# Attention and FFN sandwich: matmuls in column pieces, a new fill, and the next group's projections at other places in the step

## The chip, the cores and the metric

One core of one Trainium2 chip. The time is device microseconds of one launch; lower is better. Everything is float32.

## The reference

The input is 16 sequences of 256 rows with 128 features. Two blocks follow each other, each `x + layernorm(block(layernorm(x)))`, the layernorms without scale.

```python
q = phi(x @ Wq.T + bq); k = phi(x @ Wk.T + bk)     # phi = elu + 1, 16 heads of 8 features
v = x @ Wv.T + bv
# per head, in chunks of 128 rows, with S and z carried from chunk to chunk
scores = where(mask, q @ k.T, 0)
num = scores @ v + q @ S
den = sum(q * (cumsum(k) + z))
S, z = S + k.T @ v, z + sum(k)
attn = (num / den) @ Wo.T + bo
# FFN: h = layernorm(x) * gamma + beta; w1 and w2 from int32 with scales
ffn = x + 0.5 * (silu(h @ w1 + b1) @ w2 + b2)
```

## The kernel before, in words

The 4096 rows are 8 groups of 512 (four tiles of 128 rows, that is two sequences). Each engine runs a list of calls written out by hand, in order; semaphores join the lists. `scores(G, c)`, `numerators(G, c)` and `mask_scores(G, c)` mean tile c of group G. A fill brings groups 0 and 1 through the first part of the attention; then comes a loop over n = 1 to 6 (line 1187 for TensorE, 879 for VectorE, 643 for ScalarE, 457 for GpSimd), and a tail finishes group 7. One step n works on three groups at once: scores, numerators and output projection of group n, the projections, denominators and state of group n + 1, the first FFN matmul (`fc1`, line 1092) of group n - 1 and the second (`fc2`, line 1114) of group n - 2.

The parts that the change touches:

- **Denominators.** GpSimd multiplies q by the running sum of k (line 421). TensorE multiplies each tile, as the stationary operand, by `headsel`, a 128x16 matrix that picks heads (line 977), into 64 columns of `bank_c`. VectorE inverts them (line 765), ScalarE repeats each value 8 times into `rden_wide` (line 543), TensorE transposes that (line 984) and ScalarE copies it to `rdT` (line 550), by which VectorE scales the numerators (line 778).
- **State.** `transpose_k` (line 988) makes k of the even tiles row-major; ScalarE copies it to `ktok` (line 555); `accumulate_state` (line 1000) makes the full 128x128 product for each of two sequences, and VectorE keeps the diagonal blocks (line 770). The odd tiles' numerators start with a matmul by that state (line 1055).
- **Column pieces, as they already stand.** The other numerator matmuls (lines 1060 and 1065) have 32-column stationary tiles, one for each quarter of the 128 output partitions. The scores (lines 1032 and 1038) use pieces of 32 rows and 64 columns.
- **Next group.** GpSimd's `scale_x` makes the layernorm factors, ScalarE's `normalise_x` (line 494) applies them, TensorE transposes (line 940) and projects (lines 948, 959, 965). In the step before the change, `normalise_x(n + 1)` opens ScalarE's list and `transpose_x(n + 1)` stands behind both halves of `fc2`.
- **PSUM.** `bank_s` (four banks) holds the scores in three quarters of each bank; `bank_a` takes turns between q, fc1, k's transpose, state and fc2; `bank_b` between x's transpose, v and fc1; `bank_c` between k, denominators, the inverse, z's transpose and the output projection. Most waits of TensorE are on the engine that empties such a bank.
- **Fill.** VectorE zeroes both `vpad` buffers (lines 841, 842) and prepares w1 (lines 829, 831, 835) between the first groups' work; GpSimd makes the causal mask ahead of the first layernorm.

## Time and profile before

| | |
|---|---|
| median of 3 runs | 209.55 us (209.28 to 210.97) |
| the profiled execution | 209.48 us, span 207.8 us from its first to its last instruction |
| busy share of the span | TensorE matmul 91%, VectorE 76%, ScalarE 62%, GpSimd 56% |
| granted TensorE clock, mean | 0.987 |

PE is TensorE's matmuls, PEld its weight loads, DVE VectorE, ACT ScalarE, POOL GpSimd. A float32 matmul is two records. Matmuls overlap, so what a group of them costs is read from its start to the start of the next group. In a timeline row the columns are start, duration, engine, line, operation, operands, count, and in brackets the idle time before it and what ended that.

### The profile page before, as it was taken

How to read it: one execution, taken by the hardware profiler on the slowest of the kernel's cores; microseconds unless marked ns; L12 is line 12 of the kernel's file. 1: busy time of each engine (PE TensorE's matmuls, PEld its weight loads, DVE VectorE, ACT ScalarE, POOL GpSimd, SP SyncE). 2: the span in 40 equal slices, each digit the busy share in tenths (PEclk: the TensorE clock that was granted, in tenths of full speed). 3: DMA queues.
4: the chain of work that ended last, by engine and by line, in shares of the span. 5: the costliest groups of instructions: out<-in, count | busy, mean ns of one | idle time of the engine just before them, and what ended most of it. 6: DMA issues, size and time to landing. Idle time of an engine off the chain costs nothing.

```text
span 207.8 us, 7974 instructions
## 1 busy us (share of the span) xinstructions
PE 188.1 (91%) x3320; PEld 136.5 (66%) x3320; DVE 158.2 (76%) x382; ACT 129.6 (62%) x306; POOL 116.0 (56%) x210
## 2 busy tenths in 40 slices
PE   5779999868999999999999999999999999998970
PEld 4635777644687657966687667765786658765870
DVE  6789896996698877978697959887797857958132
ACT  3568596377472996379664987199636961335740
POOL 7330550259154288348855487438935684586853
PEclk9999999997999999999999999999999999999998
DMA  4891000000000001000010001000010001000102
GB/s 133 199 277 52 3 6 3 3 0 3 0 5 3 3 0 55 3 3 2 3 54 3 0 3 55 0 3 3 13 42 5 3 3 50 5 3 3 50 9 92
DMA packets 8073, 6.01 MB, mean 29 GB/s; under 512 B 347, under 2 KB 7014, under 8 KB 8038
## 3 DMA queue, kind: packets, MB, share of 16 engines
q1 hardware_dynamic: 8016, 5.51, 9.6%
q8 instruction: 26, 0.43, 0.8%
q14 instruction: 9, 0.07, 0.1%
q10 hardware_dynamic: 22, 0.01, 0.0%
HBM read 3.41 MB, written 2.10 MB: 27 GB/s over the span
## 4 chain that ended last, share of the span: by engine, by line
PE 42%; ACT 21%; DVE 17%; issue 10%; POOL 7%; POOLq 0%; DVEq 0%; ACTq 0%
PE bank_a L1123 10%; PE bank_b L1111 4%; DVE sm L722 4%; ACT sq_scrap L585 4%; PE bank_c L1080 3%; ACT z L563 3%; PE bank_c L948 3%; PE bank_s L1038 3%; PE bank_o L1065 3%; PE bank_s L1032 3%; PE bank_o L1060 2%; PE bank_a L1007 2%; PE bank_c L984 2%; ACT hT L569 2%; PE bank_a L1111 2%
## 5 line engine op out<-in xcount | busy, mean ns | idle before, releaser
L722 DVE TENSOR_TENSOR sm<-bank_s,causal 128x1536 f32<-128x1536 f32 x32 | 55.9, 1747 | 6.6 <-PE bank_s L1038 6.6
L1123 PE MATMUL bank_a<-w2c,act_h 128*128 128x128 f32 x224 | 28.6, 281 | 0.8 <-ACT act_h L577 0.8
L1123 PEld LDWEIGHTS bank_a<-w2c,act_h 128*128 128x128 f32 x224 | 26.1, 191 | 4.8 <-DVE state L770 1.9
L421 POOL TENSOR_TENSOR qkcum<-qT,kcum 128x512 f32<-128x512 f32 x8 | 10.2, 1281 | 30.1 <-issue 17.8
L1038 PE MATMUL bank_s<-qm,kT 32*64 32x256 f32 x512 | 20.4, 374 | 0.0
L1065 PE MATMUL bank_o<-sm,vpad 128*32 128x64 f32 x1024 | 20.2, 219 | 0.0
L408 POOL TENSOR_SCALAR tr<-t,r_t,nb_t 128x128 f32<-128x128 f32 x32 | 17.4, 556 | 0.4 <-POOL nb_t L401 0.2
L1111 PE MATMUL bank_a<-hT,w1c 128*128 128x512 f32 x28 | 16.0, 656 | 1.7 <-ACT hT L569 1.7
L506 ACT ACTIVATE xnT<-bank_b 128x512 f32<-128x512 f32 x7 | 4.2, 597 | 21.3 <-PE bank_b L940 21.3
L577 ACT ACTIVATE act_h<-bank_b,b1c 128x512 f32<-128x512 f32 (+1 forms) x16 | 10.5, 659 | 11.0 <-PE bank_b L1111 11.0
L1111 PE MATMUL bank_b<-hT,w1c 128*128 128x512 f32 (+1 forms) x32 | 17.1, 618 | 0.0
L1032 PE MATMUL bank_s<-qm,kT 32*64 32x128 f32 x512 | 15.2, 293 | 1.7 <-DVE kT L730 0.9
L1065 PEld LDWEIGHTS bank_o<-sm,vpad 128*32 128x32 f32 x1024 | 16.7, 110 | 0.0
L563 ACT ACTIVATE z<-t,r_t 128x128 f32<-128x128 f32 x32 | 10.3, 394 | 9.7 <-POOL r_t L388 9.7
L1060 PE MATMUL bank_o<-sm,vtwo 128*32 128x64 f32 x512 | 13.8, 225 | 0.0
L385 POOL TENSOR_SCALAR ve_t<-mv_t 128x4 f32<-128x4 f32 (+1 forms) x9 | 2.1, 234 | 19.7 <-DVE mv_t L696 19.7
L1060 PEld LDWEIGHTS bank_o<-sm,vtwo 128*32 128x32 f32 x512 | 8.6, 109 | 4.8 <-issue 2.2
L778 DVE TENSOR_TENSOR oT<-bank_o,rdT 128x512 f32<-128x512 f32 (+1 forms) x9 | 5.7, 631 | 7.7 <-PE bank_o L1065 7.6
L577 ACT ACTIVATE act_h<-bank_a,b1c 128x512 f32<-128x512 f32 x14 | 9.5, 676 | 3.1 <-PE bank_a L1111 3.1
L585 ACT ACTIVATE sq_scrap<-u 128x128 f32<-128x128 f32 x32 | 9.4, 300 | 2.8 <-DVE u L814 2.8
L977 PEld LDWEIGHTS bank_c<-headsel,qkcum 128*128 128x128 f32 x64 | 8.8, 202 | 3.5 <-issue 3.4
L511 ACT ACTIVATE k_exp<-bank_c,cols 128x512 f32<-128x512 f32 x8 | 5.5, 689 | 8.9 <-PE bank_c L948 8.9
(147 smaller groups left out, 459.6 us busy)
## 6 DMA issues: line engine op xcount, KB each, us to landing
y<-o_sb SPq DMA_DIRECT2D x7, 256.0 KB, 2.3
x_all<-L_attn_x SPq DMA_DIRECT2D x3, 256.0 KB, 2.8
q_sb<-L_ffn_fc_q SPq DMA_DIRECT2D x2, 256.0 KB, 4.6
s_row<-L_ffn_fc_scales SPq DMA_DIRECT2D x2, 256.0 KB, 7.2
y<-o_sb SPq DMA_DIRECT2D x2, 128.0 KB, 1.8
w_raw<-L_attn_Wk SPq DMA_DIRECT2D x1, 64.0 KB, 2.4
w_raw<-L_attn_Wq SPq DMA_DIRECT2D x1, 64.0 KB, 2.4
w_raw<-L_attn_Wv SPq DMA_DIRECT2D x1, 64.0 KB, 2.2
```

The source lines that it names most:

```text
L408: last = nc.gpsimd.tensor_scalar(tr[:, late(U), c, :], t[U % 4][:, c, :], r_t[:, 0, c:c + 1], nb_t[:, c:c + 1], ALU.mult, ALU.add)
L421: nc.gpsimd.tensor_tensor(qkcum[:], qT[G % 2][:], kcum[:], ALU.mult).then_inc(qkcum_ready, 1)
L563: last = nc.scalar.activation(z[:, c, :], t[U % 4][:, c, :], ACT.Copy, scale=r_t[:, 1, c:c + 1])
L577: nc.scalar.activation(act_h[:, i, span(U)], fc1_bank(U, i)[:, span(U)], ACT.Silu, bias=b1c[:, i:i + 1]).then_inc(act_ready, 1)
L585: last = nc.scalar.activation(sq_scrap[:, late(U), c, :], u[:, late(U), c, :], ACT.Square, scale=float(D) ** -0.5, accum_out=ss_u[:, late( ...
L722: nc.vector.tensor_tensor(sm[c % 2][:].rearrange("p g b q -> p g (b q)"), bank_s[:].rearrange("p (g j) q -> p g (j q)", g=QUADS)[:, :, 0:B ...
L1032: nc.tensor.matmul(banks[h * HP:(h + 1) * HP, g, 0:2 * HP], kT[G % 2][rows, c * P:c * P + HP], qm[G % 2][rows, c, 2 * h:2 * h + 2, 0:HP], ...
L1038: last = nc.tensor.matmul(banks[h * HP:(h + 1) * HP, g, 2 * HP:BLOCKS * HP], kT[G % 2][rows, c * P + h * HP:c * P + (h + 1) * HP], qm[G % ...
L1060: nc.tensor.matmul(bank_o[32 * g:32 * g + 32, c * P:c * P + HP], slot(vtwo[:, G % 2, :], i, c, g), sm[c % 2][:, g, i, :], start=i == 0 and ...
L1065: last = nc.tensor.matmul(bank_o[32 * g:32 * g + 32, c * P + HP:(c + 1) * P], slot(vpad[G % 2][:], j, c, g), sm[c % 2][:, g, 2 + j, :], st ...
L1111: nc.tensor.matmul(fc1_bank(U, i)[:, span(U)], w1c[:, tile(i)], hT[:, span(U)], start=True, stop=True).then_inc(fc1_in_psum, 1)
L1123: last = nc.tensor.matmul(fc2_bank(U)[:, tile(c)], act_h[:, i, tile(c)], w2c[:, i, :], start=i == 0, stop=i == FB - 1)
```

## The change

The denominators are computed with the operands exchanged: two copies of `headsel` (32 columns of `headsel8`) are stationary and each tile of q times summed k is streamed, into one quarter of `bank_c`'s partitions per tile. The reciprocal runs over 128x128 in place of 128x64. ScalarE's `widen_rden` and the transpose go; TensorE's new `widen_rden` multiplies by `headrow` (32 rows by 64 columns, eight pieces) into the unused fourth quarter of `bank_s`, at the head of the next step, and `rdT` is copied from there. The state is summed in eight 32-column pieces (64 columns of `bank_a` for group 0, of `bank_b` after) and VectorE multiplies it in two operations; the odd numerators' state matmul becomes four pieces. In the step, `normalise_x` moves a step ahead, between two `silu`; `transpose_x` and `project_k` move into and ahead of `fc2`, `project_q` ahead of the odd numerators; `phi_k` moves ahead of `second_residual`. In the fill, w1 goes to GpSimd, one `vpad` half each to ScalarE and GpSimd, the causal mask behind the first layernorm, group 0's residual ahead of the loop. At the end, `last_output(LAST - 1)` moves behind both last `second_residual`. The waits that follow from the banks' new uses change along.

```diff
             scale_x(0)
+            masks()
             scale_x(1)
+            nc.gpsimd.memset(vpad[1][:, JH * STEP // 2:], 0.0).then_inc(zeros1_ready, 1)
+            setup_w1()
...
-                if n >= 2:
+                if n == 1:
+                    scale_x(3)
+                else:
                     rstd_u(n - 2)
                     output(n - 2)
-                if n + 2 < NG:
-                    scale_x(n + 2)
+                if n + 3 < NG:
+                    scale_x(n + 3)
...
             def rdT_out(G):
                 act.wait_ge(rdT_in_psum, G + 1)
+                act.wait_ge(sm_ready, 4 if G == 0 else 4 * G + 2)
                 once(act, oT_ready, G - 2)
-                nc.scalar.activation(rdT[G % 2][:], bank_c[:], ACT.Copy).then_inc(rdT_ready, 1)
+                nc.scalar.activation(rdT[G % 2][:].rearrange("p (c q) -> p c q", q=P),
+                                     bank_s[:].rearrange("p (c j) q -> p c j q", c=TILES)[:, :, JH - 1, :],
+                                     ACT.Copy).then_inc(rdT_ready, 1)
...
             xT_out(0)
...
+            nc.scalar.activation(vpad[1][:, 0:JH * STEP // 2], ones[:, 0:1].to_broadcast([P, JH * STEP // 2]), ACT.Copy,
+                                 scale=0.0).then_inc(zeros1_ready, 1)
...
-            widen_rden(0)
-            rdT_out(0)
-            setup_w2()
...
+            rdT_out(0)
+            normalise_x(2)
             ktok_out(1)
-            rdT_out(1)
-            normalise_x(2)
+            setup_w2()
...
             for n in range(1, LAST):
-                if n >= 2:
-                    normalise_x(n + 1)
                 xT_out(n + 1)
+                if n == 1:
+                    rdT_out(n)
                 k_out(n + 1)
                 if n >= 2:
-                    normalise_t(n - 1)
+                    rdT_out(n)
+                normalise_t(n - 1)
                 q_out(n + 1)
                 v_out(n + 1)
-                if n == 1:
-                    normalise_t(n - 1)
                 hT_out(n - 1)
-                qm_out(n + 1, 0, 0)
+                for j in range(2 if n == 1 else 1):
+                    qm_out(n + 1, j, 0)
                 use_silu()
                 silu(n - 1, 0)
                 silu(n - 1, 1)
                 if n >= 2:
                     squares_u(n - 2)
-                widen_rden(n + 1)
                 silu(n - 1, 2)
-                rdT_out(n + 1)
+                if n + 1 < LAST:
+                    normalise_x(n + 2)
                 silu(n - 1, 3)
                 ktok_out(n + 1)
                 if n + 1 < LAST:
                     use_exp()
+            rdT_out(LAST)
             normalise_t(LAST - 1)
             squares_u(LAST - 2)
...
             def invert_den(G):
                 dve.wait_ge(den_in_psum, G + 1)
-                once(dve, rden_wide_ready, G - 1)
-                nc.vector.reciprocal(rden[:], bank_c[:, 0:TILES * H]).then_inc(rden_ready, 1)
+                once(dve, rdT_in_psum, G - 1)
+                nc.vector.reciprocal(rden[:], bank_c[:, 0:P]).then_inc(rden_ready, 1)
             def state_out(G):
                 dve.wait_ge(state_in_psum, G + 1)
                 fourth(dve, num_in_psum, G - 2, 3)
-                nc.vector.tensor_tensor(state[G % 2][:], bank_a[:, 2 * D:4 * D].rearrange("p (b f) -> p b f", b=2),
-                                        blockdiag[:, None, :].to_broadcast([P, 2, D]), ALU.mult).then_inc(state_ready, 1)
+                for b in range(2):
+                    last = nc.vector.tensor_tensor(state[G % 2][:, b, :].rearrange("p (g f) -> p g f", g=QUADS),
+                                                   state_part(G, b)[:, None, :].to_broadcast([P, QUADS, JH * DH]),
+                                                   blockdiag[:].rearrange("p (g f) -> p g f", g=QUADS), ALU.mult)
+                last.then_inc(state_ready, 1)
...
             nc.vector.memset(vpad[0][:], 0.0).then_inc(zeros_ready, 1)
-            nc.vector.memset(vpad[1][:], 0.0).then_inc(zeros_ready, 1)
...
+            nc.vector.tensor_copy(headsel8[:], headsel[:, None, :].to_broadcast([P, 2 * TILES, H])).then_inc(headsel8_ready, 1)
...
-            setup_w1()
             normalise_x(1)
-            setup_w1g()
...
             cumulate_k(0)
             mask_scores(0, 1)
-            invert_den(0)
-            state_out(0)
             phi_k(1)
             phi_q(1)
+            state_out(0)
+            invert_den(0)
             mask_scores(0, 2)
             cumulate_k(1)
+            mask_scores(0, 3)
             stats_x(2)
-            mask_scores(0, 3)
+            invert_den(1)
+            scale_o(0)
+            mask_scores(1, 0)
             setup_b1()
-            invert_den(1)
-            mask_scores(1, 0)
-            scale_o(0)
             attention_out(0)
+            stats_a(0)
             state_out(1)
+            mask_scores(1, 1)
+            first_residual(0)
             for n in range(1, LAST):
                 if n >= 2:
                     stats_a(n - 1)
-                mask_scores(n, 1)
-                if n == 1:
-                    stats_a(n - 1)
-                if n >= 2:
+                    mask_scores(n, 1)
                     first_residual(n - 1)
+                    phi_k(n + 1)
                     second_residual(n - 2)
-                mask_scores(n, 2)
-                if n == 1:
-                    first_residual(n - 1)
-                phi_k(n + 1)
+                    mask_scores(n, 2)
+                else:
+                    mask_scores(n, 2)
+                    phi_k(n + 1)
                 cumulate_k(n + 1)
                 phi_q(n + 1)
                 mask_scores(n, 3)
-                spread_q(n + 1, 0)
+                spread_q(n + 1, 2 if n == 1 else 1, 0)
                 invert_den(n + 1)
+                if n == 1:
+                    stats_x(3)
                 mask_scores(n + 1, 0)
                 scale_o(n)
-                if n + 2 < NG:
-                    stats_x(n + 2)
+                if n + 3 < NG:
+                    stats_x(n + 3)
                 attention_out(n)
                 state_out(n + 1)
...
             last_output(LAST - 2)
             second_residual(LAST - 1)
-            last_output(LAST - 1)
             second_residual(LAST)
             second_residual(LAST + 1)
+            last_output(LAST - 1)
             last_output(LAST)
             last_output(LAST + 1)
...
             def transpose_x(G):
                 pe.wait_ge(xn_ready, G + 1)
-                if G == 2:
-                    pe.wait_ge(w1c_ready, 1)
-                fourth(pe, act_ready, G - 3, 3)
+                if G >= 2:
+                    pe.wait_ge(state_ready, G)
...
-                    last = nc.tensor.matmul(bank_c[:, c * H:(c + 1) * H], qkcum[:, tile(c)], headsel[:],
-                                            start=True, stop=True)
+                    last = nc.tensor.matmul(bank_c[32 * c:32 * c + 32, 0:P], headsel8[:, 0:2, :].rearrange("p d h -> p (d h)"),
+                                            qkcum[:, tile(c)], start=True, stop=True)
                 last.then_inc(den_in_psum, 1)
...
+            def widen_rden(G):
+                pe.wait_ge(rden_ready, G + 1)
+                if G == 0:
+                    pe.wait_ge(headrow_ready, 1)
+                pe.wait_ge(sm_ready, 3 if G == 0 else 4 * G + 1)
+                banks = bank_s[:].rearrange("p (g j) q -> p g (j q)", g=QUADS)
+                for h in range(2):
+                    for c in range(TILES):
+                        rows = slice(32 * c, 32 * c + 32)
+                        last = nc.tensor.matmul(banks[h * HP:(h + 1) * HP, c, BLOCKS * HP:], headrow[rows, h * HP:(h + 1) * HP],
+                                                rden[rows, :], start=True, stop=True, tile_position=(32 * c, h * HP))
                 last.then_inc(rdT_in_psum, 1)
...
                 for b in range(2):
-                    v_rows = stagger(vpad[G % 2][:], 0, JH)[:, :, 2 * QUADS * b:2 * QUADS * b + QUADS, :]
-                    last = nc.tensor.matmul(bank_a[:, tile(2 + b)], ktok[:, b, :],
-                                            v_rows.rearrange("p j g e -> p g j e"), start=True, stop=True)
+                    for g in range(QUADS):
+                        quad = slice(JH * DH * g, JH * DH * (g + 1))
+                        last = nc.tensor.matmul(state_part(G, b)[quad, :], ktok[:, b, quad],
+                                                stagger(vpad[G % 2][:], 0, JH)[:, :, 2 * QUADS * b + g, :],
+                                                start=True, stop=True)
...
                 if k >= 1:
                     pe.wait_ge(sm_ready, k)
+                if k == 4:
+                    pe.wait_ge(rdT_ready, 1)
+                if G >= 1 and c == 2:
+                    pe.wait_ge(rdT_ready, G + 1)
...
-                    nc.tensor.matmul(bank_o[:, tile(c)], state[G % 2][:, c // 2, :], qT[G % 2][:, tile(c)],
-                                     start=True, stop=False, skip_group_check=True)
+                    for g in range(QUADS):
+                        nc.tensor.matmul(bank_o[32 * g:32 * g + 32, tile(c)], state[G % 2][:, c // 2, 32 * g:32 * g + 32],
+                                         qT[G % 2][:, tile(c)], start=True, stop=False, skip_group_check=True)
...
-                        pe.wait_ge(state_ready, U + 3)
+                        pe.wait_ge(ktok_ready, U + 3)
...
             transpose_x(0)
-            setup_rows()
...
             scores(0, 1)
+            setup_rows()
             transpose_k(0)
+            denominators(0)
             accumulate_state(0)
-            denominators(0)
             numerators(0, 0)
             scores(0, 2)
-            transpose_rden(0)
             numerators(0, 1)
-            setup_w1()
-            setup_b1()
+            widen_rden(0)
             scores(0, 3)
             numerators(0, 2)
+            setup_w1()
             denominators(1)
+            numerators(0, 3)
             scores(1, 0)
+            setup_b1()
+            output_projection(0)
             transpose_k(1)
-            transpose_rden(1)
-            numerators(0, 3)
             accumulate_state(1)
-            output_projection(0)
+            widen_rden(1)
+            scores(1, 1)
             for n in range(1, LAST):
-                scores(n, 1)
                 if n >= 2:
+                    widen_rden(n)
+                    scores(n, 1)
+                    transpose_x(n + 1)
                     fc2(n - 2, (0, 1))
+                    project_k(n + 1)
                 numerators(n, 0)
                 if n >= 2:
                     fc2(n - 2, (2, 3))
-                transpose_x(n + 1)
+                else:
+                    transpose_x(n + 1)
+                    project_k(n + 1)
                 scores(n, 2)
-                project_k(n + 1)
+                project_q(n + 1)
                 numerators(n, 1)
-                project_q(n + 1)
                 project_v(n + 1)
                 scores(n, 3)
-                if n >= 2:
-                    transpose_z(n - 1)
+                transpose_z(n - 1)
                 numerators(n, 2)
-                if n == 1:
-                    transpose_z(n - 1)
                 fc1(n - 1, 0)
                 fc1(n - 1, 1)
                 denominators(n + 1)
                 scores(n + 1, 0)
                 fc1(n - 1, 2)
-                transpose_rden(n + 1)
                 numerators(n, 3)
                 fc1(n - 1, 3)
                 transpose_k(n + 1)
                 output_projection(n)
                 accumulate_state(n + 1)
+            widen_rden(LAST)
```

## Rows read from the trace of the kernel before

**Rows 1.** Windows: busy us of PE, PEld, DVE, ACT, POOL (instructions), PEclk, DMA share, GB/s
```profile
44.90:52.80 7.90, 5.18 (x29) 3.01 (x21) 5.06 (x6) 5.37 (x11) 7.27 (x11) 0.78 0.01 2
60.00:173.00 113.00, 110.52 (x2018) 79.22 (x2017) 89.80 (x209) 79.01 (x183) 70.13 (x121) 1.00 0.04 12
```

**Rows 2.** Timeline of PE, step 3 of the loop, from its first scores to the next step's
```profile
81.77 0.47 PE L1032 MATMUL bank_s<-qm,kT 32*64 32x128 f32 x16
...
95.19 1.12 PE L1111 MATMUL bank_a<-hT,w1c 128*128 128x512 f32 x2 [0.21 <-ACT hT L569]
...
97.01 0.96 PE L977 MATMUL bank_c<-headsel,qkcum 128*128 128x16 f32 x8
97.90 0.47 PE L1032 MATMUL bank_s<-qm,kT 32*64 32x128 f32 x16
98.17 0.64 PE L1038 MATMUL bank_s<-qm,kT 32*64 32x256 f32 x16
...
100.15 0.66 PE L984 MATMUL bank_c<-ident,rden_wide 128*128 128x128 f32 x4 [0.28 <-ACT rden_wide L543]
100.64 0.39 PE L1055 MATMUL bank_o<-qT,state 128*128 128x128 f32 x2
100.96 0.43 PE L1060 MATMUL bank_o<-sm,vtwo 128*32 128x64 f32 x16
101.21 0.63 PE L1065 MATMUL bank_o<-sm,vpad 128*32 128x64 f32 x32
...
103.94 0.71 PE L1007 MATMUL bank_a<-vpad,ktok 128*128 128x128 f32 x4
104.59 0.47 PE L1032 MATMUL bank_s<-qm,kT 32*64 32x128 f32 x16
```

**Rows 3.** Timeline of ACT, the same step
```profile
82.91 1.65 ACT L499 ACTIVATE xn<-x_all,nb_x,r_x 128x128 f32<-128x128 f32 x4 [0.32 <-POOL nb_x L372]
...
99.48 0.61 ACT L543 ACTIVATE rden_wide<-rden 128x512 f32<-128x512 f32 x1
100.00 0.67 ACT L577 ACTIVATE act_h<-bank_a,b1c 128x512 f32<-128x512 f32 x1
...
103.52 0.38 ACT L555 ACTIVATE ktok<-bank_a 128x256 f32<-128x256 f32 x1
```

**Rows 4.** Timeline of DVE, the same step
```profile
87.48 0.69 DVE L814 TENSOR_TENSOR u<-bank_a,res 128x512 f32<-128x512 f32 x1
...
98.01 0.56 DVE L765 RECIPROCAL rden<-bank_c 128x64 f32<-128x64 f32 x1 [0.92 <-PE bank_c L977]
...
104.69 0.42 DVE L770 TENSOR_TENSOR state<-bank_a,blockdiag 128x256 f32<-128x256 f32 x1
```

**Rows 5.** Timeline of DVE, fill
```profile
3.46 1.79 DVE L842 MEMSET vpad<- 128x2080 f32 x1 [0.38 <-issue]
```

**Rows 6.** Timeline of PE, step 1 of the loop
```profile
47.04 0.66 PE L1089 MATMUL bank_c<-ident,z 128*128 128x128 f32 x4 [2.03 <-ACT z L563]
48.38 1.61 PE L1111 MATMUL bank_a<-hT,w1c 128*128 128x512 f32 x2 [0.69 <-ACT hT L569]
...
52.77 0.47 PE L1032 MATMUL bank_s<-qm,kT 32*64 32x128 f32 x16
```

**Rows 7.** Timeline of DVE, end of the tail
```profile
200.30 1.14 DVE L823 SCALAR_TENSOR_TENSOR o_sb<-u,r_u,t 128x128 f32<-128x128 f32 x4 [5.61 <-POOL r_u L430]
201.35 0.41 DVE L814 TENSOR_TENSOR u<-bank_c,res 128x256 f32<-128x256 f32 x1
201.69 0.41 DVE L814 TENSOR_TENSOR u<-bank_s,res 128x256 f32<-128x256 f32 x1
...
204.81 0.61 DVE L823 SCALAR_TENSOR_TENSOR o_sb<-u,r_u,t 128x128 f32<-128x128 f32 x2 [0.60 <-POOL r_u L430]
```

**Rows 8.** Timeline of PE, last matmuls of the tail
```profile
199.28 1.95 PE L1123 MATMUL bank_s<-w2c,act_h 128*128 128x128 f32 x16
```

**Rows 9.** DMA issues: line engine op xcount, KB each, us to landing
```profile
y<-o_sb SPq DMA_DIRECT2D x7, 256.0 KB, 2.3
```

104 lines of the change are left out of this document (53 added, 51 removed).

## The prediction

> **What bounds the kernel now.** I read the page first: TensorE's matmuls fill nearly the whole span from the loop on, at a steady clock. Matmul busy time alone is no proof, since the ends of matmuls are modelled, so the windows come next. Over the loop PE is busy 110.52 of 113 us, VectorE 89.80, ScalarE 79.01, GpSimd 70.13 [rows 1]. Then PE's timeline of one step: it is 22.82 us from the first scores to the next step's (81.77 to 104.59), and the only marked pauses are 0.21 us before the first `fc1`, on ScalarE's `hT`, and 0.28 us before the transposed inverse, on ScalarE's `rden_wide` [rows 2]. The next step repeats these; five steps (n = 2 to 6) have this length. So the loop is TensorE's list, 22.3 us of it without pauses. Per step (times 22.82 / 113) VectorE has 18.1 us of work, ScalarE 16.0 and GpSimd 14.2. The fill and step 1 are different: there TensorE waits for chains of the other engines [rows 6], and the tail ends in a chain of VectorE, ScalarE and GpSimd [rows 7].
>
> **The pieces, per step.** Four groups of matmuls change; I count from a group's start to the start of the next.
>
> - Denominators: 97.01 to 97.90, 0.89 us for eight records, each with a full weight load for 16 streamed columns [rows 2]. New: eight records, four pieces side by side, 128 columns each. The nearest row is the numerators' 16 records of 64 columns in column pieces, the same columns per quarter, 0.25 us (100.96 to 101.21). Bounds 0.25 and 0.89 us; I take 0.35, the near row and a little for the change of form: -0.54.
> - The inverse's transpose: 100.15 to 100.64, 0.49 us. New `widen_rden`: 16 records of 32x64 with 128 columns, the very form of the first half of a `scores`, 97.90 to 98.17, 0.27 us. Bounds 0.25 and 0.49: -0.22. It now stands at the head of the next step, where the same engine pays it.
> - State sums: 103.94 to 104.59, 0.65 us. New: 16 records of 32 columns; the nearest row is again 0.25 us. Bounds 0.12 (half the columns) and 0.65; I take 0.28: -0.37.
> - State part of an odd numerator: 100.64 to 100.96, 0.32 us. New: eight records with the columns of the 0.25 us row, and no change of form before what follows. Bounds 0.25 and 0.45: -0.07, twice a step, -0.14.
>
> Together -1.27 us a step.
>
> The Trainium skill, TensorEngine Tiling (Array Packing), section Key Properties, speaks against this: a change of the tiling mode, unlike a change of tile, drains TensorE. By that rule the denominators and the state sums each add one change of mode a step, because both stood before in the same full-width form as the matmuls ahead of them. The trace does not show a drain by itself: the numerators' 16 records behind full-width matmuls take 0.25 us with their change of form included [rows 2]. If each added change cost an estimated 0.1 us more than I allow, eight groups would make the sum 1.6 us smaller.
>
> **The waits, per step.** The 0.28 us before the inverse go with the operation: reciprocal and `widen_rden` are now half a step apart. The 0.21 us before `fc1` should go too, since `project_q` and with it ScalarE's q and v copies come earlier than `transpose_z`. What is late next is ScalarE before the state sums. `normalise_x` (1.65 us) now stands between the third and fourth `silu`. With `rden_wide` gone the third `silu` could start at 99.48, 4.3 us behind the first `fc1` (95.19); two `silu` of 0.67, `normalise_x` 1.65 and the `ktok` copy 0.38 bring it to 7.7, or 7.5 with the overlaps of about 0.1 us between neighbours [rows 3]. PE gets to `accumulate_state` 8.75 us behind that `fc1` now (95.19 to 103.94) and 8.75 - 0.54 - 0.49 - 0.28 - 0.07 = 7.4 then. I add a wait of 0.15 us; behind it stand `widen_rden` and the next step's scores, so the step pays it. Bounds 0 and 0.5.
>
> The other new waits I cost at nothing. `transpose_x` waits for VectorE's state multiplication; it stands one `widen_rden` and one `scores` (0.27 + 0.9 us) behind the state sums, and VectorE needs 0.42 us for it as one operation now, at most 0.84 as two [rows 2, 4]. `scores(n, 2)` waits for `rdT`, copied behind `k_exp` and `k_lin`; both halves of `fc2` cover that. `project_q` waits for `second_residual`, which empties `bank_a`: only one `scores` of some 0.9 us stands between `fc2` and it, against 0.69 us of VectorE [rows 4]. This is the tightest place.
>
> VectorE also pays. The reciprocal takes 0.56 us for 64 columns [rows 4] and now has 128: between 0.56 (length free) and 1.12 (proportional); I take 1.1. With 0.1 us more for the state VectorE has 18.8 us of work in a step, still under TensorE's. The reciprocal itself stands where VectorE waits 0.92 us for PE, and the `mask_scores` behind it waits for PE's scores too, so that wait hides it. Without that cover it costs 0.54 us a step. ScalarE loses 0.61 us a step, GpSimd nothing. In the loop the output stores leave SP's queue as before, behind the same GpSimd sum.
>
> Step: 22.82 - 1.27 - 0.49 + 0.15 = 21.2 us, 1.6 less. Step 6 has no `normalise_x` and no new wait. Five steps: -8.1 us.
>
> **Fill.** One zeroing of 1.79 us [rows 5] leaves the head of VectorE's list, ahead of the first statistics. I count half, 0.9 us, because TensorE must transpose the weights before the first x and does not become faster; bounds 0 and 1.79. The w1 operations leave VectorE's list between the two first groups: I take 0.7 us, one operation of 128x512 by the row of 0.69 us [rows 4], for the other two lie in pauses; bounds 0 and 2.1. GpSimd takes them in its wait for the first sums of k, and the mask moves into the gap between two layernorms. In groups 0 and 1 `rden_wide` leaves the chain and the longer reciprocal enters it: even, and the state's second operation costs 0.1 us twice. So -1.4 us until the scores of tile (1, 1).
>
> **Step 1.** PE pauses 2.03 and 0.69 us around `transpose_z(0)` [rows 6], and over 44.9 to 52.8 us the granted clock averages 0.78, between its two levels, after those pauses [rows 1]. From the first `fc1` to the next scores PE needs 52.77 - 48.38 = 4.39 us, against 97.90 - 95.19 = 2.71 in the full-clock step: 1.7 us lost to the half clock [rows 2, 6]. Group 0's residual is now ahead of the loop, so z comes earlier, by the two `mask_scores` that stood in front of that residual's parts, and the long pause breaks into shorter ones (x's copy, hT, the late `normalise_x(3)`). I keep their sum as it is but let the clock stay high: -1.7; bounds 0 and -4.4, with the pauses. The pieces and the wait on `rden_wide` give -1.5 here as in any step.
>
> **Tail.** Now `second_residual` of the last halves waits behind `last_output(LAST - 1)`, which waits 5.61 us for GpSimd and ends at 201.35 [rows 7]. Moved ahead, the first half goes at once and the second when PE ends, 199.28 + 1.95 = 201.2 [rows 8], 0.4 us earlier than 201.69. The first half's squares then lie in VectorE's pause, and GpSimd has one root to take behind the second in place of two: some 0.9 us more. The last output (204.81 to 205.42) is 1.3 us earlier. Three stores now leave within 1.5 us; the large one lands 2.3 us after issue [rows 9], inside what the last needs anyway; bounds 0 and 1 us. One more `widen_rden` ahead of `scores(LAST, 1)`, less two state pieces, costs 0.2: -1.1 us.
>
> **Sum.** 1.4 + 1.7 + 1.5 + 8.1 + 1.1 = 13.8 us off the profiled execution's 209.48: **195.7 us**. That execution is 0.07 us under the median of the runs, which I neglect.
>
> **Rivals.**
> - *VectorE takes part of it back* (chance 0.28). `project_q` and the scores run into `second_residual`, now behind `phi_k`, and into the longer reciprocal. If each step is late by the length of `second_residual`, 0.69 us, the time is 195.7 + 3.5 = 199.2. For it: the slack there is about 0.2 us and VectorE's share rises from 79 to 89%. Against: 0.92 us of its waiting stands right before the reciprocal.
> - *More than I count* (0.12). Pieces at their lower bounds in den and sums (0.13), no new wait (0.15), in five steps 1.4 us, the whole zeroing (0.9) and half an operation of w1 (0.4): 193.0.
> - *The pieces do not overlap* (0.04, the slower side). Each new record costs what one of the denominators' costs, 0.89 / 8 = 0.11 us. Eight, 16, 16 and twice eight make 56 records, 6.2 us in place of 2.67: 3.5 a group, 28 over eight groups. Against the other gains (2.6 us of pauses in five steps, 4.2 in fill, clock and tail) that is 209.5 + 28 - 6.8 = 231. It turns slower than before when the four groups cost more than 2.67 + 6.8 / 8 = 3.5 us instead of my 1.4. Against it: the numerators, in this very form, run 16 records in 0.25 us.
> - *Another engine sets the step* (0.04). The loop's length would be a ring of VectorE and ScalarE waits, and PE would only pause more: fill, clock and tail alone give 209.5 - 1.4 - 1.7 - 1.1 = 205.3. Against it: PE pauses half a microsecond a step.
>
> **How the numbers follow.** My forecast, 195.7 with its own range 193.5 to 198, has 0.52. The range 192.0 to 201.5 adds the first two rivals and leaves out the last two. A change of 1%, 2.1 us, is about what a measurement of this kernel can tell from none. Faster by more: 0.52 + 0.28 + 0.12 + 0.04 = 0.96. Of the pieces that do not overlap, 0.01 ends within 1% and 0.03 slower.
>
> **What would show it.** Steps 21.2 us apart; denominators 0.35, `widen_rden` 0.27, state sums 0.28 us on PE; a pause of 0.1 to 0.3 us before the state sums on `ktok`; a reciprocal of 1.1 us with no new pause of PE behind it; full clock from 44 to 52 us; the last output about 2.4 us before the end. Wrong it is if PE pauses before `project_q`, if a piece group costs over 0.5 us, or if the clock falls in step 1.

## The result, and the profile after

The changed kernel takes 198.06 us (median of 4 runs, 197.61 to 198.33), the kernel before 209.42 us beside it (4 runs): a ratio of 0.944, 95% interval 0.939 to 0.950. The forecast was 195.7 us, its range 192.0 to 201.5: right in sign and within the range, 2.4 us too low. The profiled execution took 198.33 us, its span is 196.6 us.

Three stretches carry the comparison. I read the start of each step on TensorE first (`widen_rden`, 57.32, 78.38, ... 162.58 us in the changed kernel; the first scores before).

| stretch | before | forecast | after |
|---|---|---|---|
| start until step 2 (before 58.95, after 57.32) | 58.95 us | -4.6 | -1.6 |
| steps 2 to 6, each | 22.82 us | 21.2 us | 21.05 us |
| steps 2 to 6 together | 114.1 us | -8.1 | -8.8 |
| start of the last group's scores to the end of the span | 34.77 us | -1.1 | -0.75 |

The loop gave 0.7 us more than forecast, the tail 0.35 less, and the part up to step 2 is 3.0 us short. That last one is what has to be explained.

The loop first: windows of the changed kernel, columns as in [rows 1]. The first is the five steps, the second and third lie in step 1.

```profile
57.30:162.60 105.30, 105.30 (x2245) 71.49 (x2233) 89.84 (x209) 76.65 (x176) 71.28 (x119) 1.00 0.04 13
36.10:39.50 3.40, 3.40 (x107) 2.47 (x97) 2.46 (x10) 2.12 (x10) 1.21 (x2) 0.51 0.00 0
45.00:53.00 8.00, 7.91 (x169) 4.50 (x173) 7.13 (x17) 7.28 (x14) 5.33 (x9) 1.00 0.02 4
```

PE is busy for all of 105.30 us: both pauses a step of [rows 2] are gone and none has come. The half clock of [rows 1] is gone from 45 to 53 us, but a stretch at 0.51, that is at the lower of the two levels, now lies at 36.10, where step 1 begins in this execution.

The new pieces, PE's timeline of one step of the changed kernel (compare [rows 2]):

```profile
78.38 0.47 PE L1008 MATMUL bank_s<-rden,headrow 32*64 32x128 f32 x16
...
86.38 1.13 PE L974 MATMUL bank_a<-xnT,wT 128*128 128x512 f32 x2
87.44 0.43 PE L1088 MATMUL bank_o<-qT,state 128*32 128x128 f32 x8
87.68 0.41 PE L1093 MATMUL bank_o<-sm,vtwo 128*32 128x64 f32 x16
...
92.75 1.02 PE L1144 MATMUL bank_b<-hT,w1c 128*128 128x512 f32 x2
93.70 0.43 PE L993 MATMUL bank_c<-qkcum,headsel 128*32 128x128 f32 x8
94.06 0.47 PE L1064 MATMUL bank_s<-qm,kT 32*64 32x128 f32 x16
...
99.17 0.33 PE L1034 MATMUL bank_b<-vpad,ktok 128*32 128x32 f32 x16
99.44 0.47 PE L1008 MATMUL bank_s<-rden,headrow 32*64 32x128 f32 x16
99.70 0.42 PE L1064 MATMUL bank_s<-qm,kT 32*64 32x128 f32 x16
```

From start to start: denominators 0.36 us (93.70 to 94.06), state sums 0.27, `widen_rden` 0.26, the state's part 0.24. The duration column (0.47 for `widen_rden`) overstates what a group costs, since matmuls overlap.

Now the fill. VectorE's timeline of the changed kernel:

```profile
6.47 1.40 DVE L733 TENSOR_SCALAR xn<-x_all,mv_x,r_x 128x128 f32<-128x128 f32 x4 [1.43 <-POOL r_x L366]
...
10.48 1.82 DVE L733 TENSOR_SCALAR xn<-x_all,mv_x,r_x 128x128 f32<-128x128 f32 x4 [1.37 <-POOL r_x L366]
12.23 1.76 DVE L766 SCALAR_TENSOR_TENSOR qT<-q_exp,q_lin 128x512 f32<-128x512 f32 x1
14.02 1.06 DVE L772 TENSOR_TENSOR qm<-qT,jmask 128x512 f32<-128x512 f32 x1
15.01 0.68 DVE L752 SCALAR_TENSOR_TENSOR kT<-k_exp,k_lin 128x512 f32<-128x512 f32 x1
...
22.17 1.78 DVE L752 SCALAR_TENSOR_TENSOR kT<-k_exp,k_lin 128x512 f32<-128x512 f32 x1
23.88 0.68 DVE L766 SCALAR_TENSOR_TENSOR qT<-q_exp,q_lin 128x512 f32<-128x512 f32 x1
```

and GpSimd's beside it:

```profile
10.40 0.96 POOL L472 MEMSET vpad<- 128x1040 f32 x1
11.33 0.64 POOL L456 TENSOR_SCALAR w<-q_sb 128x512 f32<-128x512 int32 x1
12.06 1.38 POOL L458 TENSOR_TENSOR w<-w,s_row 128x512 f32<-128x512 f32 x1
13.55 1.00 POOL L461 TENSOR_SCALAR w1g<-w,cols 128x512 f32<-128x512 f32 x1
...
22.12 1.29 POOL L467 TENSOR_TENSOR w2h<-w2h,s_row 128x512 f32<-128x512 f32 x1
```

One and the same VectorE operation (phi of k, L752) takes 0.68 us at 15.01 and 1.78 us at 22.17. The long one starts together with GpSimd's product for w2 (22.12 to 23.41) and ends 0.54 us behind it. The phi of q at 12.23 does the same with the product for w1 (ends 13.44; 13.44 + 0.55 = 13.99). The row reads as if VectorE stood still until GpSimd had finished. Four operations are stretched here: 0.70 (`normalise_x(1)`, beside the memset and the first w1 operation), 1.08, 0.37 and 1.10 us, 3.25 us in all. `normalise_x(0)` ahead of them takes 1.40 us in place of 1.11, beside GpSimd's selections for the causal mask (6.40 to 7.54). The first scores start at 15.83 us, against 15.96 before.

Signs of this stood in the trace before, and I had not weighed them. GpSimd's timeline of the kernel before shows the same root (of the layernorm's variance) twice, and ahead of it two selections for the mask that take 2.49 us there, beside VectorE's zeroing [rows 5], and 0.66 in the changed kernel:

```profile
2.99 2.49 POOL L353 TENSOR_SCALAR_AFFINE_SELECT causal<-causal 64x128 f32<-64x128 f32 x2
...
6.99 1.03 POOL L368 TENSOR_TENSOR r_x<-ve_x,expo 128x4 f32<-128x4 f32 x1
...
10.88 1.46 POOL L368 TENSOR_TENSOR r_x<-ve_x,expo 128x4 f32<-128x4 f32 x1
...
22.24 1.28 POOL L448 TENSOR_TENSOR w2h<-w2h,s_row 128x512 f32<-128x512 f32 x1
```

The second root, 0.43 us longer, lay beside VectorE's second w1 operation:

```profile
10.32 0.42 DVE L829 TENSOR_SCALAR w<-q_sb 128x512 f32<-128x512 int32 x1
10.78 0.69 DVE L831 TENSOR_TENSOR w<-w,s_row 128x512 f32<-128x512 f32 x1
...
23.65 0.68 DVE L730 SCALAR_TENSOR_TENSOR kT<-k_exp,k_lin 128x512 f32<-128x512 f32 x1
```

The last rows of both show that GpSimd's product for w2 is not new: it lay at 22.24 to 23.52 before, and the phi of k of group 1 began behind it, at 23.65. The change moved that phi ahead of the reciprocal and the state on VectorE's list, and so beside the product.

The tail, on PE and then on VectorE, of the changed kernel:

```profile
167.16 0.48 PE L1064 MATMUL bank_s<-qm,kT 32*64 32x128 f32 x16 [0.59 <-ACT rdT L568]
...
189.31 1.95 PE L1156 MATMUL bank_s<-w2c,act_h 128*128 128x128 f32 x16
```

```profile
191.64 2.62 DVE L848 SCALAR_TENSOR_TENSOR o_sb<-u,r_u,t 128x128 f32<-128x128 f32 x8
```

From PE's end, 191.26, to the end of the span it is now 5.3 us, before 6.6 (201.23 to 207.8, [rows 8]). A new pause of 0.59 us stands ahead of the last group's scores 2.

### The profile page after: what moved, and what is told of

It reads as the page before. It is cut to its first block, busy times and chain, and to the rows that moved or that the text cites. A ratio compares the mean times of both kernels' runs of the same rounds, so it can differ in the third digit from the quotient of the medians.

```text
span 196.6 us, 8568 instructions
## 1 busy us (share of the span) xinstructions
PE 177.8 (90%) x3609; PEld 123.1 (63%) x3609; DVE 159.4 (81%) x386; ACT 127.5 (65%) x301; POOL 119.6 (61%) x214
## 4 chain that ended last, share of the span: by engine, by line
PE 78%; DVE 9%; issue 5%; ACT 3%; POOL 2%; DMA 1%; POOLq 0%; DVEq 0%; ACTq 0%
PE bank_a L1156 13%; PE bank_a L1144 7%; PE bank_b L1144 7%; PE bank_s L1070 7%; PE bank_o L1098 7%; PE bank_s L1064 5%; PE bank_o L1093 4%; PE bank_b L980 4%; PE bank_a L974 4%; PE bank_c L963 3%; PE bank_c L1113 3%; DVE sm L744 3%; PE bank_o L1088 2%; PE bank_c L1122 2%; PE bank_s L1008 2%
## 5 line engine op out<-in xcount | busy, mean ns | idle before, releaser
L1156 PE MATMUL bank_a<-w2c,act_h 128*128 128x128 f32 x224 | 28.1, 279 | 0.8 <-ACT act_h L597 0.8
L1070 PE MATMUL bank_s<-qm,kT 32*64 32x256 f32 x512 | 21.5, 386 | 0.0
L1144 PE MATMUL bank_b<-hT,w1c 128*128 128x512 f32 (+1 forms) x32 | 16.2, 588 | 0.0
L395 POOL TENSOR_SCALAR ve_t<-mv_t 128x4 f32<-128x4 f32 (+1 forms) x9 | 3.5, 393 | 20.6 <-DVE mv_t L718 20.6
L1144 PE MATMUL bank_a<-hT,w1c 128*128 128x512 f32 x28 | 15.5, 637 | 0.1
L1093 PEld LDWEIGHTS bank_o<-sm,vtwo 128*32 128x32 f32 x512 | 10.1, 111 | 6.2 <-issue 6.1
L1064 PEld LDWEIGHTS bank_s<-qm,kT 32*64 32x64 f32 x512 | 8.2, 133 | 6.5 <-issue 4.9
L523 ACT ACTIVATE xn<-x_all,nb_x,r_x 128x128 f32<-128x128 f32 x24 | 9.8, 483 | 3.1 <-POOL nb_x L370 3.1
L424 POOL TENSOR_TENSOR res<-tr,b2h_row 128x512 f32<-128x512 f32 (+1 forms) x9 | 10.4, 1151 | 0.8
L787 DVE RECIPROCAL rden<-bank_c 128x128 f32<-128x128 f32 x8 | 7.6, 952 | 4.0 <-PE bank_c L993 4.0
```

The source lines that it names most:

```text
L424: nc.gpsimd.tensor_tensor(res[:, late(U), part(U), :], tr[:, late(U), part(U), :], b2h_row[:, None, :].to_broadcast([P, size(U), D]), ALU. ...
L1064: nc.tensor.matmul(banks[h * HP:(h + 1) * HP, g, 0:2 * HP], kT[G % 2][rows, c * P:c * P + HP], qm[G % 2][rows, c, 2 * h:2 * h + 2, 0:HP], ...
L1070: last = nc.tensor.matmul(banks[h * HP:(h + 1) * HP, g, 2 * HP:BLOCKS * HP], kT[G % 2][rows, c * P + h * HP:c * P + (h + 1) * HP], qm[G % ...
L1093: nc.tensor.matmul(bank_o[32 * g:32 * g + 32, c * P:c * P + HP], slot(vtwo[:, G % 2, :], i, c, g), sm[c % 2][:, g, i, :], start=i == 0 and ...
L1144: nc.tensor.matmul(fc1_bank(U, i)[:, span(U)], w1c[:, tile(i)], hT[:, span(U)], start=True, stop=True).then_inc(fc1_in_psum, 1)
L1156: last = nc.tensor.matmul(fc2_bank(U)[:, tile(c)], act_h[:, i, tile(c)], w2c[:, i, :], start=i == 0, stop=i == FB - 1)
```

## The experiments

**Theory:** GpSimd's setup work beside VectorE's phi and layernorm stretches these; the loop is TensorE's, so that its savings arrive whole. **Rivals:** the fill is short for a reason of its own (a chain of waits), and another engine sets the step.

### 1 and 2: GpSimd's w1 later, its w2 later

```diff
             def setup_w1():
                 pool.wait_ge(q1_here, 32)
+                pool.wait_ge(qm_dve, 1)
```

> GpSimd's three w1 operations wait for VectorE's spread_q(0); nothing else changes. Theory (a VectorE operation that reads two SBUF tiles stands still while a GpSimd operation runs): phi_q(0) falls from 1.76 to 0.68 us and spread_first from 1.06 to 0.69, the first scores start about 1.4 us earlier than 15.83; GpSimd's operations then lie beside the running sum of k, which gets up to 0.8 us longer; time 196.8 to 197.5, against 198.06. Rival (the long durations are waits for ScalarE's q, GpSimd has no part in them): durations and time as in the changed kernel, 198.1.

Measured: 196.88 us (196.15 to 198.49), ratio 0.939 (0.932 to 0.947). The phi of q and the multiplication behind it take 0.69 us each, the first scores start at 13.96 us. The w operations now lie elsewhere and stretch others: the scan of group 0 takes 2.14 us in place of 1.25.

```diff
             products(0)
-            setup_w2()
             products(1)
+            setup_w2()
             scale_x(2)
```

> GpSimd's two w2 operations move behind products(1). Theory of contention: phi_k(1) falls from 1.78 to 0.68 us, and TensorE's pause of 1.05 us before the first state numerator goes; time about 197.0. Rival (phi_k(1) waits for something else, or TensorE's pauses there only move): phi_k(1) unchanged, or time 198.1.

Measured: 196.62 us (196.14 to 198.07), ratio 0.938 (0.932 to 0.945). The phi of k of group 1 takes 0.68 us, and the phi of q of group 0, which this edit does not touch, still 1.76. By their intervals neither time alone is apart from the changed kernel's; the two lengths of the same operations are. Both profiled executions have a stretch at half clock as well (granted clock 0.50 from 28 to 32 us in experiment 1, from 36 to 38 us in 2).

### 3: both

> e1 and e2 together. Theory of contention: the gains add, 195.8 to 196.5, and most of the 3.0 us by which the fill missed the forecast is found. Rival (another chain of the fill ends just behind): not faster than the better of the two alone.

Measured: 195.13 us (194.91 to 195.7), ratio 0.930 (0.925 to 0.936): apart from the changed kernel's interval, and 2.9 us faster. VectorE's timeline of experiment 3, the operations that stood at 12.23, 14.02 and 22.17:

```profile
11.87 0.69 DVE L767 SCALAR_TENSOR_TENSOR qT<-q_exp,q_lin 128x512 f32<-128x512 f32 x1
12.60 0.69 DVE L773 TENSOR_TENSOR qm<-qT,jmask 128x512 f32<-128x512 f32 x1
...
20.74 0.68 DVE L753 SCALAR_TENSOR_TENSOR kT<-k_exp,k_lin 128x512 f32<-128x512 f32 x1
```

Not one operation of VectorE was taken away, and not one of GpSimd's; only which of them lie side by side was changed. Step 1 starts 2.5 us earlier (33.57 in place of 36.10) and step 2 3.2 us earlier (54.09 in place of 57.32). Not all of this is the edit's doing, since from 30 to 50 us the granted clock is 1.00 here. Experiment 4 has the changed kernel's fill and ran at 1.00 there too; against it step 1 starts 2.2 us earlier (33.57 and 35.76) and step 2 1.9 us (54.09 and 56.01).

### 4: the last outputs in the old order

```diff
+            last_output(LAST - 1)
             second_residual(LAST)
             second_residual(LAST + 1)
-            last_output(LAST - 1)
             last_output(LAST)
```

> last_output(LAST - 1) stands ahead of the two last second_residual again, everything else as changed. The forecast's tail term: 1.3 us slower, 199.4. Rival (the three stores queue up behind one another at the end, so an earlier last output lands no earlier): 198.1.

Measured: 199.07 us (198.19 to 199.85), ratio 0.950 (0.943 to 0.957). The times' intervals overlap, so I read the amount from the profile: PE ends at 189.94 us and the span at 196.5, 6.6 us as before the change, against 5.3. The move is worth 1.2 to 1.3 us, forecast 1.3.

The profile shows one thing more. Up to the tail this is the changed kernel; VectorE's four operations are stretched (1.82, 1.32 behind a wait of 0.36, 1.06 and 1.78 us), and PE pauses 1.93, 1.00 and 1.47 us in the fill, against 1.92, 1.05 and 1.47 in the changed kernel (an earlier pause is 0.31 and 0.98). Yet there is no half clock in step 1. Windows and PE's timeline of experiment 4:

```profile
30.00:60.00 30.00, 27.26 (x615) 17.94 (x614) 27.59 (x79) 21.22 (x49) 15.01 (x28) 1.00 0.01 3
```

```profile
35.76 0.47 PE L1008 MATMUL bank_s<-rden,headrow 32*64 32x128 f32 x16
...
38.20 0.66 PE L955 MATMUL bank_b<-ident,xn 128*128 128x128 f32 x4
...
56.01 0.47 PE L1008 MATMUL bank_s<-rden,headrow 32*64 32x128 f32 x16
```

and the same rows of the changed kernel:

```profile
36.10 0.73 PE L1008 MATMUL bank_s<-rden,headrow 32*64 32x128 f32 x16
...
39.48 0.68 PE L955 MATMUL bank_b<-ident,xn 128*128 128x128 f32 x4
...
57.32 0.47 PE L1008 MATMUL bank_s<-rden,headrow 32*64 32x128 f32 x16
```

Step 1 takes 20.25 us at full clock and 21.22 with the half clock, which so cost 1.0 us in that execution. Experiment 5's profiled execution is at 1.00 from 30 to 60 us too, and there VectorE's four operations take 2.92, 0.68, 1.06 and 1.78 us.

### 5: the state in full width again

```diff
-                    for g in range(QUADS):
-                        quad = slice(JH * DH * g, JH * DH * (g + 1))
-                        last = nc.tensor.matmul(state_part(G, b)[quad, :], ktok[:, b, quad],
...
+                    last = nc.tensor.matmul(state_part(G, b), ktok[:, b, :],
+                                            v_rows.rearrange("p j g e -> p g j e"), start=True, stop=True)
...
-                    for g in range(QUADS):
-                        nc.tensor.matmul(bank_o[32 * g:32 * g + 32, tile(c)], state[G % 2][:, c // 2, 32 * g:32 * g + 32],
...
+                    nc.tensor.matmul(bank_o[:, tile(c)], state[G % 2][:, c // 2, :], qT[G % 2][:, tile(c)],
```

> The changed kernel with the state sums and the state's part of the numerators in full width again, the sums back in two 128x128 products and VectorE's copy from them; everything else stays. Theory (TensorE has no gap in steps 2 to 6, so its saving arrives whole): the sums go back from 0.27 to about 0.65 us and the state part from 0.24 to 0.32 us twice a step, 0.54 us a step, 2.7 us over the five full steps and some 0.7 us in step 1 and the ends; 201.5 us (200.7 to 202.3), steps of 21.6 us. Rival (another engine sets the step, TensorE's time is cover): steps of 21.05 us still, 197.8 to 198.5 us.

Measured: 199.87 us (199.41 to 200.97), ratio 0.958 (0.954 to 0.962), apart from the changed kernel's. The steps are 21.43 us ((163.95 - 56.79) / 5), 0.38 longer. So TensorE does set the step and the rival falls. But 0.54 was expected, and the sums alone (0.64 to 0.27 us) account for all of the 0.38. Nothing is left for the state's part of the numerators; experiment 10 looks at it alone.

### 6 and 9: the old places in a step

For groups 2 and up, TensorE's list is this again, `normalise_x` and `phi_k` stand where they stood, and `rdT_out` comes right behind `normalise_x` at the head of ScalarE's step:

```diff
-                    transpose_x(n + 1)
                     fc2(n - 2, (0, 1))
-                    project_k(n + 1)
                 numerators(n, 0)
...
                     fc2(n - 2, (2, 3))
+                transpose_x(n + 1)
                 scores(n, 2)
-                project_q(n + 1)
+                project_k(n + 1)
                 numerators(n, 1)
+                project_q(n + 1)
                 project_v(n + 1)
```

> The changed kernel with the column pieces and the fill kept, but for groups 2 and up the next group's transposes, keys, queries and values, normalise_x, rdT_out and phi_k back at the places of before in a step. Theory (the places are worth the waits that they removed, 0.49 us a step): 21.5 us a step, 200.3 us (199.3 to 201.2). Rival 1 (with the shorter pieces TensorE has 1.27 us less work to hide the others behind, so that the old places cost up to that more): steps of 22.0 to 22.8 us, 203 to 207 us. Rival 2 (with the shorter pieces the old places cost nothing): 197.8 to 198.5 us.

Measured: 197.82 us (197.52 to 199.22), ratio 0.946 (0.943 to 0.950): by the time, the places are worth nothing. By the profile the steps are 21.34 us, 0.29 longer. Both can be true, for two more things differ. The edit puts `normalise_x(3)` behind `ktok_out(2)`, which by experiment 8 gains 0.9 us; and while the profiled execution, at 199.22 the longest, has two stretches at half clock (granted clock 0.64 from 15 to 19 us, 0.57 from 36.5 to 40.5; 0.982 over the span), the other four have mean clocks of 0.992 to 0.999, where the changed kernel's four have 0.985 to 0.991. I repeated it on the kernel of experiment 8, which has `normalise_x(3)` there already and no half clock.

> e8, which has neither half clock nor a late fill, with the old places of e6 for groups 2 and up. Theory (the places are worth the 0.28 us of e6's pause ahead of fc1 in each step, and e6's time hid this behind half clock that most of its executions did not have): steps of 21.35 us as in e6, five times 0.3 us more than e8, 195.5 us (195.0 to 196.0). Rival (the places are worth nothing in time, as e6's median says): 193.6 to 194.5 us.

Measured: 195.27 us (194.75 to 195.32), ratio 0.934 (0.932 to 0.937), against 194.02 and 0.929 (0.926 to 0.931) of experiment 8. Steps of 21.34 us again ((159.54 - 52.85) / 5). PE's timeline shows the wait of [rows 2] back:

```profile
87.90 1.13 PE L1146 MATMUL bank_a<-hT,w1c 128*128 128x512 f32 x2 [0.21 <-ACT hT L586]
```

So the places are worth 0.29 us a step, 1.25 us in all.

### 7 and 8: the rest of the fill, and ScalarE's order in step 1

Experiment 7 is experiment 3 with the zeros of `vpad[1]` on VectorE, where it waits ahead of `normalise_x(0)`, and w1g on ScalarE:

```diff
             stats_x(0)
+            nc.vector.memset(vpad[1][:, JH * STEP // 2:], 0.0).then_inc(zeros1_ready, 1)
             normalise_x(0)
...
             v_out(1)
+            act.wait_ge(w1_step, 2)
+            nc.scalar.activation(w1g[:], w1[:], ACT.Copy, scale=cols[:, 3:4]).then_inc(w1g_ready, 1)
```

> Both waits of e3 kept, and nothing of GpSimd's beside VectorE's work on SBUF in the fill: the zeros of the second half of vpad[1] go to VectorE, into its wait ahead of normalise_x(0), and w1g to ScalarE, behind v_out(1). Theory (each VectorE operation that GpSimd stretched in the fill delays the first steps by what it was stretched): normalise_x(1) goes from 1.53 to 1.1 us and the scan of group 0 from 2.1 to 1.25 us, 1.3 us in all, 193.8 us (193.3 to 194.4). Rival (these two are hidden behind TensorE's and ScalarE's fill, or ScalarE's 0.7 us more takes it back): 194.8 to 195.5 us.

Measured: 194.87 us (194.25 to 195.25), ratio 0.933 (0.930 to 0.936), the same as experiment 3. `normalise_x(1)` did go from 1.53 to 1.12 us, but VectorE then waits 0.62 us for ScalarE's q. The scan still takes 1.69 us beside GpSimd's product (16.56 to 17.83), and step 2 starts at 53.97 in place of 54.09. A stretched operation costs only where nothing else is late.

Experiment 8 is experiment 7 with this:

```diff
-                if n + 1 < LAST:
+                if 1 < n < LAST - 1:
                     normalise_x(n + 2)
                 silu(n - 1, 3)
                 ktok_out(n + 1)
+                if n == 1:
+                    normalise_x(n + 2)
```

> e7, and in step 1 ScalarE's normalise_x(3) behind ktok_out(2) instead of ahead of it. Theory (TensorE's only idle time in front of steps 2 to 6 is the 0.9 us ahead of the state sums of group 2, behind ktok_out(2) that stands in ScalarE behind normalise_x(3)): 0.9 us less than e7, 192.9 us (192.4 to 193.5). Rival (the wait turns into one of transpose_x(3) on the later normalise_x(3)): within 0.3 us of e7.

Measured: 194.02 us (193.28 to 194.28), ratio 0.929 (0.926 to 0.931). The pause of 0.96 us that PE had ahead of the state sums of group 2, on `ktok`, is gone, and step 2 starts at 52.75 us, 1.2 earlier. The two times' intervals touch; the pause, and step 1 of 19.49 us in place of 20.53, show the gain.

### 10: the state's part of the numerators alone in full width

On the kernel of experiment 8, the second edit of experiment 5 alone.

> e8 with the state's part of the numerators alone in full width, two 128x128 products in place of eight pieces; the sums stay in pieces. Theory (what the pieces save there, 0.31 to 0.24 us, the operation ahead of them gives back: project_q and fc1 take 1.06 us in front of pieces and 0.96 us in front of full width): steps of 21.05 us within 0.05, 193.7 to 194.3 us. Rival (the state's part saves 0.14 us a step, as its own rows read): 21.2 us a step, 0.7 to 1.1 us more than e8, 194.7 to 195.1 us.

Measured: 193.46 us (193.33 to 193.59), ratio 0.926 (0.925 to 0.928), overlapping experiment 8's, a little under the range expected, and the lowest time of all, 4.6 us under the changed kernel. Steps of 21.05 us ((157.67 - 52.41) / 5), as with pieces. PE's timeline of experiment 10, to be held against 86.38 to 87.91 of the changed kernel above:

```profile
81.47 1.12 PE L976 MATMUL bank_a<-xnT,wT 128*128 128x512 f32 x2
82.43 0.39 PE L1089 MATMUL bank_o<-qT,state 128*128 128x128 f32 x2
82.75 0.43 PE L1094 MATMUL bank_o<-sm,vtwo 128*32 128x64 f32 x16
82.99 0.63 PE L1099 MATMUL bank_o<-sm,vpad 128*32 128x64 f32 x32
```

Full width takes 0.32 us and pieces 0.24, but `project_q` ahead of it takes 0.96 us from start to start in front of full width and 1.06 in front of pieces. The three groups together are 1.52 us here (81.47 to 82.99) and 1.53 in the changed kernel (86.38 to 87.91).

### 11: the pause of the tail

```diff
             numerators(LAST, 0)
-            scores(LAST, 2)
             fc2(LAST - 2, (2, 3))
+            scores(LAST, 2)
             numerators(LAST, 1)
```

> e8, and in the last group's step TensorE's second half of fc2 ahead of scores 2, as in the steps before, so that it covers ScalarE's copy of the widened reciprocals. Theory (the pause of 0.59 us ahead of scores 2 is on the path to the end): 193.4 us (193.1 to 193.7). Rival (the work behind it waits for VectorE and ScalarE, which the later scores 2 delay by 1.4 us): 194.0 to 194.8 us.

Measured: 194.16 us (193.87 to 194.97), ratio 0.930 (0.928 to 0.933), the same as experiment 8. On PE, experiment 8 has

```profile
162.59 0.48 PE L1066 MATMUL bank_s<-qm,kT 32*64 32x128 f32 x16 [0.59 <-ACT rdT L565]
```

and experiment 11 has none there, but, ahead of scores 3,

```profile
166.63 0.48 PE L1066 MATMUL bank_s<-qm,kT 32*64 32x128 f32 x16 [0.90 <-DVE sm L745]
```

The rival holds: in this part of the tail VectorE's masking is next in line, and the pause moves behind it.

## Why the prediction was right, and where it was not

**Loop: right, but the sum is in part luck.** Denominators 0.36 us (forecast 0.35), `widen_rden` 0.26 (0.27), sums 0.27 (0.28). The claim that TensorE's list is the loop is shown by experiment 5: 0.37 us put back into the sums makes each step 0.38 longer. No run puts back the denominators or `widen_rden`; what they gave is read from the rows. Two small terms failed, and by luck they cancel:

- "State part of an odd numerator ... -0.07, twice a step": it is worth nothing (experiment 10). The trouble was the phrase "no change of form before what follows". The pieces remove the change of form behind this group and put one ahead of it, and 0.10 us appear in the operation ahead.
- "I add a wait of 0.15 us" before the state sums: in steps 2 to 6 it does not occur. In step 1 it does, with 0.96 us, where ScalarE's `normalise_x(3)` itself waits 1.26 us for GpSimd.

The two waits went. The 0.21 us on `hT` went for the reason given; with the old places it comes back (experiment 9), and the numerators ahead of it are 0.28 us longer from start to start (87.06 to 87.90 there, 91.22 to 91.78 in the changed kernel). The 0.28 us on `rden_wide` went with that operation and not with the places.

The pieces give 0.53 + 0.23 + 0.38 = 1.14 us a step and the waits 0.49, of the 1.77 measured (22.82 - 21.05). The other 0.14 are a balance of terms that I had not counted. The groups ahead of the old pauses are 0.63 us shorter from start to start, more than the marked 0.49; the first half of `fc2`, now behind x's transposes, takes 1.79 us in place of 1.98; the state's pieces are 0.08 us shorter, twice. Against that `fc1` ahead of the denominators, `project_q`, `project_v` and the second half of `fc2` each take 0.09 to 0.10 us longer.

The rule of the Trainium skill that the prediction weighed (TensorEngine Tiling (Array Packing), section Key Properties: a change of tiling mode drains TensorE) is seen at two places of three, as time in the group ahead of the change. Ahead of the state's part a change costs 0.10 us (experiment 10). Ahead of the denominators `fc1` takes 0.95 us in front of pieces (92.75 to 93.70), and in the kernel before, in front of full width, 0.86 (to 97.01, [rows 2]):

```profile
96.15 1.02 PE L1111 MATMUL bank_b<-hT,w1c 128*128 128x512 f32 x2
```

So the denominators' 0.53 us are 0.44 with their neighbour. Ahead of the sums the output projection takes 1.02 us in front of pieces and 1.01 in front of full width (experiment 5). Why that place differs stays open. The 0.1 us a change that the prediction set as a condition is thus about what two places show; the pauses and `fc2`, which gave more than forecast, covered it.

Two figures of the rivals are off, without effect on the forecast. At their stated lower bounds denominators and sums give 0.10 + 0.16 = 0.26 us a step and not 0.13, so "more than I count" ends at some 192.4 us; and 0.49 us in five steps is 2.45 us of pauses, not 2.6.

**Reciprocal: mis-sized, without effect.** It takes 0.96 us for 128 columns (forecast 1.1), in VectorE's wait for PE, and PE does not pause behind it. The place that I called the tightest, `project_q` behind `second_residual`, shows no pause, so the rival in which VectorE takes part back falls in the loop.

**Fill: here the forecast failed.** Step 1 starts at 36.10 us, and by the forecast it would have been 1.4 us ahead of the kernel before, whose step 1 starts here:

```profile
35.50 0.47 PE L1032 MATMUL bank_s<-qm,kT 32*64 32x128 f32 x16
```

That is 2.0 of the missing 3.0 us. The zeroing and w1 did leave VectorE: `normalise_x(1)` starts at 10.48 us, before at 12.38. What came behind lost it again. Two steps of the prediction failed. "GpSimd takes them in its wait for the first sums of k" was costed at nothing: GpSimd was idle there indeed; what I did not ask is whether its work would disturb VectorE's. And groups 0 and 1 were called "even", which left out that the phi of k of group 1 moves beside the product for w2. Together that stretched four VectorE operations by 3.25 us. Experiment 3 takes three of the four out of the way, shortens the fourth to 1.53 us and lengthens the scan to 2.13, so that VectorE has 2.0 us less. By the times it gains 2.9 us; at the same clock, against experiment 4, it is 1.9 to 2.2. Step 1 then starts 1.9 us earlier than before the change, where I had forecast 1.4.

The Trainium skill states the mechanism (GPSIMD Engine Reference, section Specifications: GpSimd shares its SBUF interfaces with VectorE, and contends with VectorE instructions that have two SBUF inputs or run in a two-port mode). The runs agree for phi, the multiplication behind it and the scan, which read two SBUF operands. `mask_scores` reads one operand from PSUM and takes 1.75 us beside GpSimd's product for w1 in experiment 7 (15.62), as it does elsewhere. `normalise_x` was stretched too, 1.82 and 1.53 us against 1.12, and 2.92 in experiment 5, where it met the product for w1; whether it runs in such a mode no row shows.

**Step 1: "let the clock stay high" failed in the profiled execution, and the fill alone does not decide it.** Both pauses around `transpose_z(0)` are gone, and from the first `fc1` to the next scores it is now 2.27 us, against 4.39 [rows 6]. But the half clock moved to 36.10 to 39.48 us. The five groups there take 3.38 us, and 2.44 in experiment 4 at a granted clock of 1.00. Step 1 takes 21.22 us, and 20.25 in experiment 4, in sum what the forecast gives (58.95 - 35.50 - 1.7 - 1.5); this is the other 1.0 of the missing 3.0 us. That VectorE's stretched chain caused it would be the obvious reading: of PE's pauses in the fill, 1.92, 1.05 and 1.47 us, the first is 0.55 in experiment 3 and the second is gone (the third, 1.38 there, is `widen_rden(0)`'s new wait for a mask). Experiment 4 speaks against it, with the same chain, nearly the same pauses and no half clock. What decides it stays open.

**Tail: the move is worth 1.2 to 1.3 us as forecast** (experiment 4). The missing 0.35 us lies on PE, whose list from the last group's head to its end takes 28.68 us, 0.48 more than before where I had 0.2. The new pause of 0.59 on `rdT` lies there: in the full steps the second half of `fc2` covers that copy, in the last group it stands behind scores 2. But closing it gained nothing (experiment 11), so that this pause is the cause is not shown.

## What to carry to other kernels

An idle engine is not free room: before moving work onto GpSimd, list what VectorE does in the same microseconds. Here VectorE operations with two SBUF operands that met a 128x512 operation of GpSimd under way ended about 0.55 us behind it. Beside GpSimd's root over 128x4 (44.20 to 45.22 in the changed kernel) the phi of k still took 0.68 us (44.59). Reordering VectorE's own list can bring about the same meeting, as with the product for w2. A piece of a matmul list is priced with its neighbours, from the start of the group ahead to the start of the group behind, since a change of form can move its cost into the neighbour. When a time says that an edit is worth nothing, compare step lengths in the trace first, and repeat it in a kernel without the disturbance (experiments 6 and 9). When one profiled execution shows a half clock, find another with the same list ahead of it before naming a cause (experiment 4).

## What the runs showed of the hardware that was not expected

- A 128x512 VectorE operation with two SBUF inputs took 1.76 us in place of 0.68 beside one GpSimd product of 1.38 us: it ended some 0.55 us behind that, nearly its own full length.
- The same list with nearly the same pauses ahead ran 3.4 us of step 1 at a granted clock of 0.51 in one profiled execution (the changed kernel's) and at 1.00 in another (experiment 4's): 21.22 and 20.25 us for the step.
- A change between full-width matmuls and column pieces showed as 0.09 to 0.10 us in the group ahead of it, at two places of three.
- VectorE's reciprocal takes 0.56 us for 64 columns [rows 4] and 0.96 for 128.
